# Message sums of a graph layer: 125 tokens at a time, in pieces of six gathers through two halves of a ring

### What does this kernel compute?

```python
agg = jax.ops.segment_sum(x[src], dst, num_segments=num_nodes)
deg = jax.ops.segment_sum(jnp.ones_like(dst, dtype=x.dtype), dst, num_segments=num_nodes)
deg = jnp.maximum(deg, 1.0)
agg = agg / deg[:, None]
return x + alpha * (agg @ W.T + b)
...
# in the whole: x normalised, then both layers on it, summed
xn = _layernorm(x, axis=-1)
x = x + _L0_gnn_ref(xn, edge_index, 1250, alpha, W, b) + _L0_mix_ref(xn[None], ...)[0]
x = x + _L0_ffn_ref(_layernorm(x, axis=-1)[None], FW)[0]
```

### What does the change do?

- Ten sums of 125 tokens take the place of the twenty windows. A sum has three pieces of six gathers (more, where the edges need it), and the pieces go in turn through two halves of a ring of twelve slots. A half is freed as a whole; one copy sets the six indices of a piece, and a gather reads 128 rows.
- A piece's mask is one instruction of VectorE. On TensorE the mask is now the stationary operand and the gathered rows the moving one: two matmuls of 512 columns and one of one column for the degree. The sum stands token by channel and is transposed (`TURN_AT`) before its product with the weights.
- The degree has a PSUM bank of its own, so the shared `work` banks are four where they were five.
- The front is reordered: the loads, the powers on GpSimd, the high parts of the transposed rows now on ScalarE, the graph weights' transposes among the values; the bounds of the sums are computed on VectorE after the split rows. The last piece stands at ("it", 3, 10), the last product at ("att", 1).
- VectorE waits for `acc` at the eighth step of the first MLP group instead of ahead of that group.

```diff
-    EH = 10
-    STEPS = ET // EH
-    NWIN = 2 * NT
-    HALF = ((0, 63), (63, 62))
+    VISITS, PIECES, HALVES = 6, 3, 2
+    STEPS = (ET + VISITS - 1) // VISITS
+    ETP = STEPS * VISITS
...
-    WINDOW_AT = [("v", 9), ("qk", 0, 5), ("it", 0, 4), ("it", 0, 8), ("qk", 1, 5), ("it", 1, 1), ("it", 1, 4),
-                 ("it", 1, 8), ("qk", 2, 5), ("it", 2, 0), ("it", 2, 3), ("it", 2, 7), ("qk", 3, 5), ("it", 3, 0),
-                 ("it", 3, 2), ("it", 3, 6), ("it", 3, 8), ("att", 9), ("proj", 2), ("proj", 5)]
-    PRODUCT_AT = [("it", 0, 2), ("it", 0, 10), ("it", 1, 3), ("it", 1, 10), ("it", 2, 1), ("it", 2, 8), ("it", 3, 1),
-                  ("it", 3, 7), ("proj", 1), ("proj", 7)]
-
-    def windows_at(place_):
-        return [w for w in range(NWIN) if WINDOW_AT[w] == place_]
+    PIECE_AT = [("v", 9), ("qk", 0, 1), ("qk", 0, 3), ("it", 0, 1), ("it", 0, 4), ("it", 0, 6), ("it", 0, 9),
+                ("qk", 1, 1), ("qk", 1, 3), ("it", 1, 0), ("it", 1, 2), ("it", 1, 4), ("it", 1, 6), ("it", 1,
+                8), ("qk", 2, 0), ("it", 1, 10), ("qk", 2, 4), ("it", 2, 1), ("it", 2, 3), ("it", 2, 5),
+                ("it", 2, 7), ("it", 2, 9), ("qk", 3, 1), ("qk", 3, 2), ("it", 3, 0), ("it", 3, 2), ("it", 3,
+                4), ("it", 3, 6), ("it", 3, 8), ("it", 3, 10)]
+    TURN_AT = [("qk", 0, 4), ("it", 0, 7), ("qk", 1, 4), ("it", 1, 5), ("qk", 2, 1), ("it", 2, 2), ("it", 2,
+               8), ("qk", 3, 3), ("it", 3, 5), ("att", 0)]
+    PRODUCT_AT = [("qk", 0, 5), ("it", 0, 8), ("qk", 1, 5), ("it", 1, 6), ("it", 1, 10), ("it", 2, 3), ("it",
+                  2, 9), ("qk", 3, 4), ("it", 3, 6), ("att", 1)]
+    GW_AT = 6
...
-    work = (0, 1, 2, 3, 4)
-    KV, ATT, AGG = 5, 6, 7
-    DEG = 256
+    work = (0, 1, 2, 3)
+    DEG, KV, ATT, AGG = 4, 5, 6, 7
...
-    ring = at("ring", [T, EH, 2 * D], F16, o_x)
-    oh = at("oh", [T, EH, 64], F16, o_oh)
-    idx = at("idx", [T, EH], I32, o_idx)
+    ring = at("ring", [128, HALVES * VISITS, 2 * D], F16, o_x)
+    oh = at("oh", [T, HALVES * VISITS, T], F16, o_oh)
+    idx = at("idx", [128, HALVES * VISITS], I32, o_idx)
...
+            load_x(0)
             sp.dma_start(alc[:, 0:1], row_broadcast(alpha, 128)).then_inc(ld["bias"], 16)
             for j, row in enumerate((gb, b2, bp)):
                 sp.dma_start(brow[0:1, j, :], row.unsqueeze(0)).then_inc(ld["bias"], 16)
+            load_x(1)
+            for row, a, b in ((g1, 0, 4), (be1, 4, 8), (g2, 8, 12), (be2, 12, 16), (bqkv[0:2 * D], 16, 24), (b1, 24, 32)):
+                sp.dma_start(prm[a:b, :], row.rearrange("(c p) -> c p", p=128)).then_inc(ld["params"], 16)
             sp.dma_start(wvs[:, :, :], Wqkv[:, 2 * D:3 * D].rearrange("(c p) n -> p c n", p=128)).then_inc(ld["wv"], 16)
+            load_x(2)
             for i in range(2):
                 sp.dma_start(pms[DH * i:DH * i + DH, :], Pm).then_inc(ld["pm"], 16)
+            sp.dma_start(bvb[:, :], row_broadcast(bqkv[2 * D:3 * D], T)).then_inc(ld["bvb"], 16)
+            sp.wait_ge(normed, NT)
             sp.dma_start(gws[:, :, :], gW.rearrange("(c p) d -> p c d", p=128)).then_inc(ld["gw"], 16)
-            sp.dma_start(bvb[:, :], row_broadcast(bqkv[2 * D:3 * D], T)).then_inc(ld["bvb"], 16)
+            sp.dma_start(wqk[:, :, :], Wqkv[:, 0:2 * D].rearrange("(c p) n -> p c n", p=128)).then_inc(ld["wqk"], 16)
             for g, (t0_, tn) in enumerate(GROUPS):
-                if g == 1:
-                    sp.dma_start(wqk[:, :, :], Wqkv[:, 0:2 * D].rearrange("(c p) n -> p c n", p=128)
-                                 ).then_inc(ld["wqk"], 16)
                 sp.wait_ge(x16_ready, t0_ + tn)
-                by_rows(tile_rows(d_x16, t0_, tn), x16[:, t0_:t0_ + tn, :], ld["x16_out"])
+                by_rows(tile_rows(d_x16, t0_, tn), x16[:, t0_:t0_ + tn, :].bitcast(F32), ld["x16_out"])
             sp.wait_ge(bias_rows, 1)
             for rows in (d_y, d_res):
                 sp.dma_start(rows[N:N + 1, :], bhl[1:2, :].bitcast(F32)).then_inc(rows_out["zero"], 16)
+            sp.wait_ge(bounds_ready, 1)
+            evacuated(sp, "params")
...
-            def rows_of(w):
-                gp.reg_load(place_, bounds[w:w + 1, 0:1])
-                count = gp.value_load(bounds[w:w + 1, 1:2], min_val=1, max_val=STEPS)
+            def gather_piece(h):
+
+                gp.reg_add(turn[h], turn[h], 1)
+                gp.reg_add(asked, asked, 1)
+                tile_ = gp.snap(place_, min_val=0, max_val=ETP - VISITS)
+                gp.wait_ge(used_half[h], turn[h])
+                nc.gpsimd.tensor_copy(idx[:, h * VISITS:(h + 1) * VISITS], icol[:, bass.ds(tile_, VISITS)]
+                                      ).then_inc(idx_set, 1)
+                gp.wait_ge(idx_set, asked)
+                gp.sem_inc(pieces_asked, 1)
+                for b in range(h * VISITS, (h + 1) * VISITS):
+                    gp.indirect_dma_start(out=ring[:, b, :].bitcast(F32), out_offset=None, in_=d_x16,
+                                          in_offset=bass.IndirectOffsetOnAxis(ap=idx[:, b:b + 1], axis=0)
+                                          ).then_inc(got[b], 16)
+                gp.reg_add(place_, place_, VISITS)
+
+            for u in range(NT):
+                gp.reg_load(place_, bounds[u:u + 1, 0:1])
+                for j in range(PIECES - 1):
+                    gather_piece((PIECES * u + j) % HALVES)
+                count = gp.value_load(bounds[u:u + 1, 1:2], min_val=1, max_val=STEPS)
                 with gp.Fori(0, count) as _i:
-                    gp.reg_add(turn, turn, 1)
-                    tile_ = gp.snap(place_, min_val=0, max_val=ET - EH)
-
-                    def set_index(b):
-                        gp.wait_ge(used_row[b], turn)
-                        nc.gpsimd.tensor_copy(idx[:, b:b + 1], icol[:, bass.ds(tile_ + b, 1)]).then_inc(idx_set[b], 1)
-
-                    set_index(0)
-                    for b in range(EH):
-                        gp.wait_ge(idx_set[b], turn)
-                        if b + 1 < EH:
-                            set_index(b + 1)
-                        else:
-                            gp.sem_inc(rounds_set, 1)
-                        gp.indirect_dma_start(out=ring[:, b, :], out_offset=None, in_=d_x16,
-                                              in_offset=bass.IndirectOffsetOnAxis(ap=idx[:, b:b + 1], axis=0)
-                                              ).then_inc(got[b], 16)
-                    gp.reg_add(place_, place_, EH)
-
-            for w in range(NWIN):
-                rows_of(w)
+                    gather_piece((PIECES * u + PIECES - 1) % HALVES)
...
+            def rows_high(j):
+                sc.wait_ge(first_norm, j + 1)
+                for t in tiles(j):
+                    sc.wait_ge(normed, t + 1)
+                    nc.scalar.activation(x16[:, t, 0:D], hn[:, t, :], ACT.Identity, scale=r24[:, t:t + 1]
+                                         ).then_inc(x16_high, 1)
+
+            def rows_by_feature(j):
+                c0, cn = CH[j]
                 for c in range(C):
                     bank = filled(sc, ("hT", c, j))
+                    nc.scalar.activation(hTh[:, c, c0:c0 + cn], bank[:, 0:cn], ACT.Identity, scale=g1c[:, c:c + 1],
+                                         bias=be1c[:, c:c + 1])
                     read_out(nc.scalar.activation(hTf[:, c, c0:c0 + cn], bank[:, 0:cn], ACT.Identity,
                                                   scale=g1c[:, c:c + 1], bias=be1c[:, c:c + 1]), ("hT", c, j))
-                sc.wait_ge(first_norm, 2 * j + 2)
-                for t in tiles(j):
-                    nc.scalar.activation(x16[:, t, 0:D], xin[:, t, :], ACT.Identity, scale=r24[:, t:t + 1],
-                                         bias=n24[:, t:t + 1])
-                    sc.wait_ge(normed, t + 1)
-                    nc.scalar.activation(xin[:, t, :], xin[:, t, :], ACT.Identity, scale=r24[:, t:t + 1],
-                                         bias=n24[:, t:t + 1]).then_inc(x_scaled, 1)
-            sc.wait_ge(first_norm, 8)
+
+            sc.wait_ge(bias_sum, 1)
+            sc.wait_ge(pads_set, 3)
+            nc.scalar.copy(bhi[:, :, :], brow[0:1, 1:3, :]).then_inc(bias_high, 1)
+            for j in range(2):
+                nc.scalar.copy(bhl[64 * j:64 * j + 1, :], brow[0:1, 1 + j, :]).then_inc(bias_high, 1)
+            sc.wait_ge(ld["wv"], 16)
+            evacuated(sc, "params")
+            for j in range(2):
+                rows_by_feature(j)
+                if j == 0:
+                    nc.scalar.copy(wvh[:, :, :], wvs[:, :, :]).then_inc(wv_high, 1)
+            for j in range(2):
+                rows_high(j)
+            rows_by_feature(2)
+            rows_high(2)
...
+            def low_rows(j):
+
+                c0, cn = CH[j]
+                for c in range(C):
+                    evacuated(ve, ("hT", c, j))
+                    nc.vector.tensor_tensor(hTl[:, c, c0:c0 + cn], hTf[:, c, c0:c0 + cn],
```

(232 more changed lines are left out.)

254 lines of the change are left out of this document (109 added, 145 removed).

### What does the profiler show before the change?

How to read it: one execution, slowest core, us unless ns; L and a number is a source line. 1 busy time by engine, 2 the same in 40 slices (tenths; PEclk the granted TensorE clock), 3 DMA queues, 4 the chain that set the end, 5 groups by cost and what they waited for, 6 DMA issues and landing times.

```text
span 748.6 us, 12555 instructions
## 1 busy us (share of the span) xinstructions
PE 610.6 (82%) x4460; PEld 488.1 (65%) x4460; DVE 315.9 (42%) x746; ACT 201.8 (27%) x397; POOL 362.5 (48%) x526
## 2 busy tenths in 40 slices
PE   1498799896999959995179988998798999953994
PEld 1376578775798748984159778676586887942442
DVE  7795165353364424544016432253467253432111
ACT  0772154241242313423015120132433023300110
POOL 3816857828778286845457870764000010103672
PEclk9879799898699859999569965798999999985998
DMA  9164535534545255547974550431630006277451
GB/s 234 46 223 129 155 109 159 155 97 127 151 131 152 69 155 148 150 139 182 239 163 130 158 160 26 138 103 51 185 79 1 1 0 222 81 250 269 152 189 65
DMA packets 66364, 100.50 MB, mean 134 GB/s; under 512 B 34086, under 2 KB 34326, under 8 KB 66178
## 3 DMA queue, kind: packets, MB, share of 16 engines
q0 software_dynamic: 47920, 60.81, 30.0%
q1 hardware_dynamic: 18383, 38.89, 17.4%
HBM read 86.65 MB, written 13.65 MB: 134 GB/s over the span
## 4 chain that ended last, share of the span: by engine, by line
PE 50%; DMA 16%; issue 11%; POOL 10%; DVE 8%; POOLq 1%; SPq 1%; ACT 1%; DVEq 1%; ACTq 0%
PE bank L1227 21%; PE bank L1219 19%; DMA ring<-x_rows,idx 9%; POOL ring L635 7%; PE bank L1277 3%; DMA acc<-acc_kept 3%; PE bank L1329 3%; PE bank L1235 3%; POOL idx L626 2%; DMA pms<-in_L_mix_Pmat 1%; DVE hTl L932 1%; PE bank L1280 1%; DVE x L939 1%; DMA ys<-y_rows,token 1%; DMA x_rows<-x 1%
## 5 line engine op out<-in xcount | busy, mean ns | idle before, releaser
L635 POOL DMA_INDIRECT ring<-x_rows,idx x200 | 248.0, 1240 | 49.2 <-POOL idx L626 30.9
L1277 PE MATMUL bank<-oh,ring 125*128 125x63 f16 (+1 forms) x1600 | 91.0, 206 | 67.6 <-DMA ring<-x_rows,idx 58.3
L1277 PEld LDWEIGHTS bank<-oh,ring 125*128 125x128 f16 x1600 | 67.4, 105 | 79.7 <-issue 62.1
L626 POOL COPY idx<-icol 125x1 int32 x200 | 38.9, 194 | 133.6 <-PE bank L1280 109.9
L1047 DVE TENSOR_REDUCE nmax<-bank 125x2 f32<-125x512 f32 x80 | 51.9, 684 | 115.7 <-PE bank L1219 115.7
L791 ACT ACTIVATE ering<-bank,nmax 125x256 f32<-125x256 f32 x160 | 63.3, 476 | 73.0 <-DVE nmax L1047 51.6
L664 POOL TENSOR_SCALAR nmean<-mv 125x4 f32<-125x4 f32 (+1 forms) x6 | 1.5, 250 | 143.0 <-DVE mv L871 143.0
L730 ACT COPY degr<-bank 1x63 f32<-1x63 f32 (+1 forms) x20 | 4.0, 202 | 203.2 <-PE bank L1282 203.2
L1219 PE MATMUL bank<-kv,eqT 128*125 128x65 f32 x320 | 49.3, 312 | 3.8 <-DVE attn L1012 2.9
L1219 PEld LDWEIGHTS bank<-kv,eqT 128*125 128x125 f32 x320 | 48.3, 233 | 4.9 <-DVE attn L1012 3.6
L1219 PE MATMUL bank<-fw,yT 128*128 x104 | 48.1, 607 | 0.6 <-issue 0.4
(11 more groups left out here) (226 smaller groups left out, 1255.1 us busy)
## 6 DMA issues: line engine op xcount, KB each, us to landing
ring<-x_rows,idx POOLq DMA_INDIRECT x200, 5.5
fw<-in_L_ffn_W SPq DMA_DIRECT2D x3, 1024.0 KB, 7.7
fw<-in_L_ffn_W SPq DMA_DIRECT2D x1, 3072.0 KB, 14.6
gst<-in_x SPq DMA_DIRECT2D x10, 224.0 KB
acc_kept<-gst SPq DMA_DIRECT2D x10, 224.0 KB
acc<-acc_kept SPq DMA_DIRECT2D x1, 2240.0 KB
wqk<-in_L_mix_Wqkv SPq DMA_DIRECT2D x1, 2048.0 KB, 11.9
w1s<-in_L_mix_W SPq DMA_DIRECT2D x1, 2048.0 KB, 29.2
```

Of the source, the lines that this page charges most:

```text
L626: nc.gpsimd.tensor_copy(idx[:, b:b + 1], icol[:, bass.ds(tile_ + b, 1)]).then_inc(idx_set[b], 1)
L635: gp.indirect_dma_start(out=ring[:, b, :], out_offset=None, in_=d_x16, in_offset=bass.IndirectOffsetOnAxis(ap=idx[:, b:b + 1], axis=0)).th ...
L1277: nc.tensor.matmul(bank[:, c * width:(c + 1) * width], ring[:, b, k * D + c * 128:k * D + (c + 1) * 128], oh[:, b, 0:width], start=False, ...
```

### What were the times without the change?

| what | value |
|---|---|
| median of three runs | 755.19 us (751.94 to 759.34) |
| the profiled execution's own time, its span | 750.36 us, 748.6 us |
| TensorE matmul busy | 610.6 us (82%) |
| VectorE, ScalarE, GpSimd busy | 315.9, 201.8, 362.5 us |
| granted TensorE clock, mean | 0.872 of full |
| chain that ended last | TensorE 50%, DMA 16%, issue 11%, GpSimd 10%, VectorE 8% |

### Faster or slower?

The kernel now needs 10.4% less time.

The changed kernel takes 676.1 us (median of four runs, 673.89 to 678.29) where the kernel before took 754.1 us beside it. The ratio is 0.8956, 95% interval 0.8897 to 0.9016. The profiled execution took 673.89 us with a span of 672.1 us, 76.5 us less than before. TensorE's matmul is busy 581.2 us (86%) where it was 610.6 us, its granted clock is 0.945 where it was 0.872, and GpSimd is busy 245.5 us where it was 362.5 us.

A forecast was written before the change was run, and what follows sets the result against it. The prediction took the kernel as bound by its message windows between values and projection. It summed 45 (waits) + 15 (acc, weights) + about 5 (clock) minus about 5 (masks) to 60 us: 755 becomes 695 us, between 673 and 722.

The forecast's parts named there:

- GpSimd's asking and the ring of one window bound the kernel: Between values and projection: GpSimd spends 248.0 us on 200 gathers; the next window cannot be asked for before TensorE enters this one.
- a piece of six gathers is asked for in 7.8 us: On GpSimd: about 6 x 1.24 + 0.4 = 7.8 us a piece, 235 us for 30 pieces where 322 us stood.
- 45 of the 58.3 us of waits go: TensorE ahead of the summing matmuls: asking runs ahead into the other half, saving about 45 of 58.3 us waiting for gathers.
- TensorE's own work hardly moves: In the sums: two matmuls of 512 columns take eight narrow ones' 0.41 us; transposes about offset the twenty gathers less.
- the clock gives 5 us: On TensorE: a clock that falls less often saves about 5 us.
- the kept rows of the graph layer (acc) and the second-layer weights, earlier, give 15 us: After the last windows leave the projection: acc's 20.59 us load and the weights' splitting behind it come earlier, about 15 us.
- masks built for a whole piece, which TensorE awaits, cost 5 us: At the sums: TensorE now awaits whole-piece masks, a loss of about 5 us.
- the front is even: Front of the kernel: less work on VectorE, but TensorE's first values wait for the bounds, computed last; counted as no change.
- The way to end slower: Thirty stops instead of twenty, 1.5 us each, and 15 us at the front cancel the gain: 765 us; chance of slower 0.03.

### Why was the prediction right, and where its terms were off?

The forecast was 695 us, between 673 and 722, and the kernel takes 676.1 us: the way and the range were right, the gain forecast as 60 us was 78.

The main cause is the end of TensorE's waits for gathered rows, and of the lower clock that went with them. With every gather after the first window left out, and all else as before the change, the kernel took 682.9 us where it took 753.7: 71 of the 78 us. In the traces these waits are 58.3 us before and 0.6 us after. What ends them has two parts that overlap:

| | 125 rows a gather | 128 rows a gather |
|---|---|---|
| one window at a time in the ring | 753.7 to 755.5 us (the kernel before) | 708.5 us |
| six gathers at a time through two halves, with the rest of the change | 688.8 us | 676.1 us (the changed kernel) |

With the old loop, 128 rows are worth 47 us; with the new one 12.7 us. Either part removes most of the same waits. The second half is needed for the new loop: with one half of six, and 128 rows, the kernel took 749.7 us. That is slower than the old loop with 128 rows, whose ten slots are freed one by one, where a half is freed as a whole. The halves were not run apart from the new places, matmuls and front; by the run without gathers these can add little more than 6.8 us, if the effects add up.

- That GpSimd's asking and the ring of one window bound the kernel where the change acts: right, for without the gathers the 71 us went. The prediction read two gaps of 0.18 us into the 1.61 us of a gather; the trace has one, beside the 0.19 us copy, the 1.22 us request and a gap of 0.02.
- That a piece of six gathers is asked for in 7.8 us: near, with two errors that cancel. The request was taken to stay at 1.24 us, but it fell to 0.95 us; the gaps of 0.30 us between requests and 0.79 us behind the index copy were left out. A piece took 8.4 us.
- That 45 of the 58.3 us of waits go: too low, 57.7 went. The step that failed is that the prediction saw nothing in the gather of 128 rows in place of 125. The rows land 3.7 us after they are asked for, where it was 5.5. With 125 rows, as the prediction reckoned, the changed kernel took 688.8 us, a gain of 65 us against the 60 forecast; these waits are 8.4 us there, all of them in the last head pair, which with its attention takes 93.7 us in place of 82.6. There run the large loads that the prediction did name as holding pieces up; with 128 rows one gather is still 11.27 us on its way beside them, but TensorE waits only 0.6 us.
- That TensorE's own work hardly moves: right. At full clock two matmuls of 512 columns and one of one take 0.49 us a gather where nine narrow ones took 0.46, and the busy time on the sums and degrees went from 106.7 us for 200 gathers to 97.1 for 180.
- That the clock gives 5 us: too low. TensorE's busy time on everything but the sums fell from 503.9 to 484.1 us, although the transposes of the sums are added; the granted clock rose from 0.74 to 0.92 in the last head pair and attention. That the clock goes with the waits is shown the other way round too: with one half put in place of two, the 1469 matmuls of the stage that ends with the last queries and keys were busy 24.3 us longer, at a clock of 0.92 in place of 0.99.
- That the kept rows of the graph layer (acc) and the second-layer weights, earlier, give 15 us: wrong in size. The prediction took the transfer's 20.59 us from the chain, but TensorE had the first MLP group to work on meanwhile; it waited 3.4 us for the split weights before and not at all after. That stage went from 27.3 to 23.6 us. With VectorE's wait for acc put back ahead of the group the kernel took 676.8 us, because acc had landed by then.
- That masks built for a whole piece, which TensorE awaits, cost 5 us: near. These waits went from 9.2 to 17.6 us.
- That the front is even: right. It and the first queries and keys ended at 106.0 us, before at 105.0. TensorE waited 16.5 us for the bounds of the sums, and the values began at 44.9 us where they had begun at 40.0. Other parts of the front made up for it: the first rows are asked for from 47.6 us on, where it was 62.4, and the queries and keys begin at 79.5 us, where it was 84.0.
- The way to end slower, thirty stops at 1.5 us each and 15 us at the front, did not come about: the waits for masks and rows in all the stops are 18.2 us. Its own terms make 60 us, which would give 755 us and not the 765 it names.

So the size of the forecast is in part luck: the 11 us or so too many for acc stand against 13 us too few for the waits and some 15 too few for the clock.

The sum by TensorE's trace: its idle time fell from 138.0 to 90.9 us and its busy time from 610.6 to 581.2 us, 47.1 + 29.4 = 76.5 us, the difference of the spans.

### What carries over to other kernels?

Before a loop is rebuilt to hide a transfer, try the shape of the transfer: three padding rows in a gather, put into the kernel before and nothing else, were worth 47 us, where the whole change gave 78. A wait in the chain counts only as far as the bounding engine stands idle in it: the 20.59 us load of acc cost TensorE 3.4 us of waiting, while 58.3 us of TensorE's own waits for gathered rows went with 71 us. And a set of gathers has to be asked for while the set ahead of it is summed: in the changed kernel, taking away the second half of the ring cost 73.6 us.

### What was not expected of the hardware?

In the same kernel, a gather of 125 rows of 2 KB takes GpSimd 1.22 us to ask for and lands in 5.5 us, and one of 128 rows takes 0.97 us and lands in 3.7 us (medians); the gather of 125 rows makes 144 packets more. In the changed kernel the request takes 1.2 and 0.95 us. Float16 or float32 words made no difference. The Trainium skill, "DMA: Bandwidth & Descriptors", section "Why a DMA increments its semaphore by 16 and not by 1", says that a transfer is spread over the largest number of engines up to 16 that divides the slowest dimension of both its sides. If both sides count as the rows of the gather, 128 rows would use 16 engines and 125 rows 5, by that rule; but the section does not speak of gathers by index, and it names an exception for some direct copies issued from GpSimd. The direction agrees with the runs, but no run here shows how many engines a gather used, and only these two counts of rows were run. Why the request itself is shorter on GpSimd stays open.
